# Start of an attention block on 8 cores: table loads behind the first weights, no PSUM clear, finer items and another order

### What does this kernel compute?

```python
# x: (32, 16, 16, 256) float32
x = x + L0(group_norm(x))          # 32 groups; window attention 8x8, shift 4, 16 heads, cosine q and k
                                   # logits + 16*sigmoid(bias), bias = relu(coords @ w1.T + b1) @ w2.T gathered
t = tokens(x)
t = t + causal_attention(ln(t))    # 256 tokens an image, 16 heads of 16
t = t + experts(ln(t))             # 8 experts, softmax gates, top 2 kept, gates not renormalised
```

```python
def _gn(v, G=32, eps=1e-05):
    g = v.reshape(B_, H_, W_, G, C_ // G)
    m = jnp.mean(g, axis=(1, 2, 4), keepdims=True)
    s = jnp.var(g, axis=(1, 2, 4), keepdims=True)
    return ((g - m) / jnp.sqrt(s + eps)).reshape(v.shape)
```

### Which lines change?

- The loads of the bias network's inputs (5, from GpSimd's queue) and of the two identities (2, from ScalarE's queue) are issued by SyncE, behind the first two weight chunks and the second pair's x.
- The four PSUM buffers are no longer cleared by VectorE.
- P1 is split into P1a and P1b on ScalarE, and the normalisation itself (G2n) is split off from the seed of its square root (G2b), so that they have places of their own.
- TensorE, ScalarE and VectorE have another order, and the fill products another distribution (56 large ones before, 48 after). On VectorE G2b.0 stands ahead of P1a.0 and G3x.0 ahead of G1.1.
- TensorE's wait for the bfloat16 identity stands at the fill products and at G4q, no longer at G3a to G3d.

```diff
--- before.py
+++ after.py
@@ -83,28 +83,28 @@
 
 ORDER = {engine: [(name, int(pair)) for name, pair in (item.split(".") for item in order.split())] for engine, order in {
 "tensor": """
-        G2a.0 G2b.0 G2a.1 G2b.1 T1.0 G3a.0 T2.0 G3b.0 G3c.0 G3d.0 G3a.1 G3b.1 G3c.1 T3.0 G4q.0 G4k.0 T4.0 G3d.1 M0.0
-        M1.0 M2.0 M3.0 T6.0 Mr.0 Ws0.0 Ws1.0 Ws2.0 Wv0.0 Wv1.0 Ws3.0 Wt0.0 G4q.1 G4k.1 Wv2.0 Wt1.0 M0.1 Wv3.0 Wt2.0
-        Wt3.0 M1.1 M2.1 WOt.0 M3.1 WOp.0 Mr.1 Ws0.1 Ws1.1 L1t.0 L2.0 LM1a.0 Wv0.1 Wv1.1 Wt0.1 LM1b.0 Ws2.1 Wt1.1 Ws3.1
-        LM1c.0 Wv2.1 LM2a.0 Wv3.1 Wt2.1 Wt3.1 LM2b.0 LM1r.0 WOt.1 LM2c.0 WOp.1 S10.0 S11.0 S12.0 V10.0 V11.0 LM2r.0
...
+        G2a.0 G2b.0 T1.0 G3a.0 G2a.1 T2.0 G2b.1 G3b.0 G3c.0 G3d.0 G3a.1 G3b.1 T3.0 T4.0 G4q.0 G4k.0 G3c.1 M0.0 M1.0 M2.0
+        M3.0 T6.0 Mr.0 G3d.1 Ws0.0 Ws1.0 Ws2.0 Wv0.0 Wv1.0 Ws3.0 Wt0.0 G4q.1 G4k.1 M0.1 M1.1 Wv2.0 M2.1 M3.1 Wv3.0 Wt1.0
+        Wt2.0 Mr.1 Wt3.0 Ws0.1 WOt.0 Ws1.1 WOp.0 Wv0.1 Wv1.1 Ws2.1 Ws3.1 L1t.0 Wt0.1 Wt1.1 L2.0 LM1a.0 Wv2.1 LM1b.0
+        Wv3.1 Wt2.1 Wt3.1 LM1c.0 WOt.1 LM2a.0 WOp.1 LM1r.0 S10.0 S11.0 S12.0 V10.0 V11.0 S13.0 L1t.1 V12.0 LM2b.0 V13.0
...
     """,
     "scalar": """
-        P1.0 G2b.0 G2b.1 T2.0 P2.0 G3a.0 G3b.0 G3c.0 G3d.0 G3n.0 G3a.1 T2x.0 G3b.1 G3c.1 G4q.0 G4k.0 G3d.1 Mr.0 Ws0.0
-        Ws1.0 G3n.1 Ws2.0 Wv0.0 Wv1.0 Ws3.0 G4q.1 G4k.1 Wv2.0 Wv3.0 P3.0 WOt.0 Mr.1 L1n.0 Ws0.1 Ws1.1 L1t.0 P4.0 L2.0
-        Wv0.1 Wv1.1 Ws2.1 Ws3.1 Wv2.1 Wv3.1 WOt.1 LM1r.0 S10.0 L1n.1 S11.0 S12.0 LM2r.0 L1t.1 S13.0 L2.1 Q1a.0 Q1b.0
-        S20.0 S21.0 S22.0 S23.0 Q2a.0 Q2b.0 LM1r.1 S10.1 LOt.0 S11.1 S12.1 E1n.0 S13.1 E1a.0 Q1a.1 Q1b.1 LM2r.1 E1b.0
...
+        P1a.0 G2b.0 P1b.0 G2n.0 G3a.0 T2.0 P2.0 G2b.1 G2n.1 G3b.0 G3c.0 G3d.0 T2x.0 G3n.0 G3a.1 G3b.1 G4q.0 G4k.0 G3c.1
+        P3.0 Mr.0 G3d.1 Ws0.0 Ws1.0 G3n.1 Ws2.0 Wv0.0 Wv1.0 Ws3.0 G4q.1 G4k.1 Wv2.0 Wv3.0 Mr.1 Ws0.1 WOt.0 Ws1.1 Wv0.1
+        Wv1.1 L1n.0 Ws2.1 Ws3.1 L1t.0 P4.0 L2.0 Wv2.1 Wv3.1 WOt.1 LM1r.0 S10.0 S11.0 L1n.1 S12.0 S13.0 L1t.1 Q1a.0 Q1b.0
+        L2.1 LM2r.0 S20.0 S21.0 S22.0 S23.0 Q2a.0 Q2b.0 LM1r.1 LOt.0 S10.1 S11.1 E1n.0 S12.1 Q1a.1 S13.1 LM2r.1 E1a.0
...
     """,
     "vector": """
-        G1.0 G2a.0 P1a.0 P1b.0 G2b.0 G1.1 G2a.1 G3x.0 G2b.1 T1.0 G3x.1 T0.0 T2.0 G3a.0 G3b.0 G3c.0 G3d.0 G3s.0 G3n.0
-        T3.0 G3a.1 G3b.1 G3c.1 G4b.0 T4.0 M0.0 M1.0 M2.0 M3.0 T5.0 G3d.1 G3s.1 Ws0.0 Ws1.0 G3n.1 Ws2.0 Wt0.0 G4b.1 Ws3.0
-        Wt1.0 M0.1 Wt2.0 Wt3.0 M1.1 M2.1 WOt.0 M3.1 WOp.0 L1n.0 L1t.0 Ws0.1 Ws1.1 L2.0 LM1a.0 Wt0.1 LM1b.0 Wt1.1 Ws2.1
-        Ws3.1 LM1c.0 LM2a.0 Wt2.1 Wt3.1 LM2b.0 WOt.1 LM2c.0 WOp.1 L1n.1 L1t.1 L2.1 LM1a.1 LM1b.1 LT1y.0 LM1c.1 LT2y.0
...
+        G1.0 G2a.0 G2b.0 P1a.0 P1b.0 G3x.0 G1.1 T1.0 G2a.1 G3a.0 G2b.1 T0.0 T2.0 G3x.1 G3b.0 G3c.0 G3d.0 G3s.0 G3n.0
+        T3.0 G3a.1 G4b.0 G3b.1 T4.0 M0.0 M1.0 M2.0 M3.0 T5.0 G3c.1 G3d.1 G3s.1 Ws0.0 Ws1.0 G3n.1 Wt0.0 Ws2.0 G4b.1 Ws3.0
+        M0.1 M1.1 M2.1 M3.1 Wt1.0 Wt2.0 Wt3.0 Ws0.1 WOt.0 Ws1.1 WOp.0 L1n.0 L1t.0 Ws2.1 Wt0.1 Wt1.1 Ws3.1 L2.0 LM1a.0
+        LM1b.0 Wt2.1 Wt3.1 LM1c.0 WOt.1 LM2a.0 WOp.1 L1n.1 L1t.1 LM2b.0 LM2c.0 L2.1 LM1a.1 LT1y.0 LM1b.1 LM1c.1 LM2a.1
...
         X3.0 E1a.1 X4.0 X5.0 X6.0 E1c.1 X0.1 X7.0 E2l.1 E2y.1 X1.1 X2.1 X3.1 X4.1 X5.1 X6.1 X7.1
     """,
     "gpsimd": """
@@ -123,7 +123,7 @@
 BIAS, LOW = 64, 96
 
 
-FILL = {("G2b", 0): 2, ("G2a", 1): 15, ("G2b", 1): 5, ("M1", 0): 3, ("M3", 0): 3, ("Ws0", 0): 1, ("Ws2", 0): 2, ("Ws3", 0): 2, ("Wt1", 0): 8, ("M2", 1): 3, ("Ws0", 1): 8, ("L1t", 0): 5, ("L2", 0): 4, ("LM1c", 0): 4, ("LM2a", 0): 2, ("Ws2", 1): 3, ("Wt1", 1): 1, ("WOt", 1): 2, ("S23", 0): 2, ("LM1c", 1): 2, ("S13", 1): 1}
+FILL = {("T1", 0): 12, ("T2", 0): 3, ("M1", 0): 4, ("M2", 0): 3, ("Ws0", 0): 2, ("G4q", 1): 4, ("M0", 1): 5, ("M1", 1): 4, ("M2", 1): 1, ("WOt", 0): 3, ("L1t", 0): 3, ("LM1b", 0): 3, ("Ws3", 1): 1, ("LM2c", 0): 1, ("S12", 0): 1, ("S21", 0): 6, ("S22", 0): 2, ("LM1c", 1): 1, ("LM2a", 1): 4}
 USES = {"G3a": 1, "G3b": 1, "G3c": 1, "G3d": 1, "T1": 1, "T2": 1, "T3": 1, "T4": 1, "T6": 1, "G4q": 1,
         "M0": 2, "M1": 2, "M2": 2, "M3": 2, "Ws0": 2, "Ws1": 2, "Ws2": 2, "Ws3": 2, "Wt0": 1, "Wt1": 1, "Wt2": 1, "Wt3": 1,
         "WOt": 1, "WOp": 1, "L1t": 1, "L2": 3, "LM1a": 2, "LM1b": 2, "LM1c": 2, "LM2a": 2, "LM2b": 2, "LM2c": 2,
@@ -166,7 +166,7 @@
 
 
     "gn_mean": dict(G1=4), "gn_dev": dict(G2a=1), "gn_seed": dict(G2b=1), "gn_scale": dict(G2b=1),
-    "gn_norm": dict(G2b=4), "xparts": dict(G3x=4), "x_half": {f"X{n}": 1 for n in range(8)},
+    "gn_norm": dict(G2n=4), "xparts": dict(G3x=4), "x_half": {f"X{n}": 1 for n in range(8)},
 
 
     "qk_sq": dict(G3a=1, G3b=1, G3c=1, G3d=1), "qk_ss": dict(G3s=1), "qk_seed": dict(G3n=1), "qk_unit": dict(G3n=2),
@@ -362,6 +362,11 @@
             for n, (k, (a, b)) in enumerate(W_CHUNKS):
                 if n == 2:
                     sp.dma_start(gn_c[1], x_chan[1].rearrange("c p t -> p c t")).then_inc(DMA["xchan_loaded"][1], 16)
+                    for dst, src in ((coords, c_coords), (w1, cpb_w1), (b1, cpb_b1), (w2, cpb_w2),
+                                     (scale_b[:], logit_scale.partition_broadcast(P))):
+                        sp.dma_start(dst, src).then_inc(cpb_loaded, 16)
+                    sp.dma_start(ident[:], c_ident).then_inc(ident_loaded, 16)
+                    sp.dma_start(identb[:], c_identb).then_inc(identb_loaded, 16)
                     for dst, src in ((bv_c[:], bv), (bo_b[BIAS:P], bo.partition_broadcast(P - BIAS)), (side[:], c_side), (reg_q[:], c_reg_q),
                                      (reg_k[:], c_reg_k), (pick[:], c_pick), (keep[:], c_keep)):
                         sp.dma_start(dst, src).then_inc(consts_loaded, 16)
@@ -395,10 +400,6 @@
 
         @block.gpsimd
         def _(pool):
-
-            for dst, src in ((coords, c_coords), (w1, cpb_w1), (b1, cpb_b1), (w2, cpb_w2),
-                             (scale_b[:], logit_scale.partition_broadcast(P))):
-                pool.dma_start(dst, src).then_inc(cpb_loaded, 16)
 
             for b in lv:
                 pool.memset(b[:, :, :, DH:VW], 1.0).then_inc(cv_ready, 1)
@@ -442,8 +443,6 @@
         @block.scalar
         def _(act):
             act.dma_start(avg[:], c_avg).then_inc(avg_loaded, 16)
-            act.dma_start(identb[:], c_identb).then_inc(identb_loaded, 16)
-            act.dma_start(ident[:], c_ident).then_inc(ident_loaded, 16)
             act.preload_act_table_set("natural_log_exp_and_others")
             def split_weights(chunks):
 
@@ -464,7 +463,9 @@
                 act.activation(dst, mid, ACT.Exp, scale=-0.5).then_inc(S[seed], 1)
 
             def run(phase, i):
-                if phase in ("P1", "P2", "P3", "P4"):
+                if phase in ("P1a", "P1b"):
+                    split_weights(("ab".index(phase[2]),))
+                if phase in ("P2", "P3", "P4"):
 
                     n = 2 * (int(phase[1]) - 1)
                     split_weights((n, n + 1))
@@ -489,6 +490,8 @@
 
                     b, c = BUF["G2b", i, 0]
                     rsqrt_seed(1, "G2b", i, free[b], c + 1, "gn_seed", sm[i][:, 2], sm[i][:, 3], sm[i][:, 4])
+                if phase == "G2n":
+
                     wait(act, S["gn_scale"], at("gn_scale", "G2b", i, 1))
                     for n in (0, 2, 1, 3):
                         x = gn_c[i][:, n // 2, 256 * (n % 2):256 * (n % 2) + 256]
@@ -676,9 +679,6 @@
         @block.vector
         def _(v):
 
-            for bank in pb:
-                v.memset(bank[:], 0.0)
-
             v.memset(eb[:], 0.0).then_inc(pads_ready, 1)
             v.memset(bias[0:BIAS].bitcast(F32), 0.0).then_inc(pads_ready, 1)
             v.memset(halves[0:BIAS].bitcast(F32), 0.0).then_inc(pads_ready, 1)
@@ -819,7 +819,7 @@
 
                     for img in range(2):
                         own = slice(256 * img, 256 * img + 256)
-                        wait(v, S["gn_norm"], at("gn_norm", "G2b", i, 2 * img + 2))
+                        wait(v, S["gn_norm"], at("gn_norm", "G2n", i, 2 * img + 2))
                         v.tensor_copy(s_h[i][:, :, own], gn_c[i][:, :, own]).then_inc(S["xparts"], 1)
                         wait(v, S["xparts"], at("xparts", "G3x", i, 2 * img + 1))
                         v.tensor_tensor(s_l[i][:, :, own], gn_c[i][:, :, own], s_h[i][:, :, own].bitcast(F32),
@@ -1048,11 +1048,12 @@
 
                 n = FILL.get((phase, i), 0)
                 for _ in range(n):
-                    if phase in ("G2a", "G2b", "T1", "T2"):
+                    if phase in ("G2a", "G2b", "T1", "T2", "G3a"):
                         pe.wait_ge(avg_loaded, 16)
                         pe.wait_ge(pads_ready, 1)
                         pe.matmul(pb[b][:, 0:P], avg[:], avg[:], start=True, stop=True)
                         continue
+                    pe.wait_ge(identb_loaded, 16)
                     pe.matmul(pb[b][:, 0:512], identb[:], identb[:].unsqueeze(1).to_broadcast([P, 4, P]), start=True, stop=True)
 
             def to_channels(phase, i, src):
@@ -1188,7 +1190,6 @@
 
```

(37 more changed lines are left out.)

### Where does the old version spend its time?

The page is one execution under the profiler, slowest core; times in us unless marked ns, Lnnn a source line. Parts: engine busy times, 40 slices in busy tenths (PEclk is TensorE's granted clock), DMA queues, the critical chain, the costliest instruction groups (busy, mean ns, idle before and its releaser), DMA issues.

```text
span 241.2 us, 7781 instructions; the slowest of 8 cores (235.9 to 241.2 us)
## 1 busy us (share of the span) xinstructions
PE 215.5 (89%) x3424; PEld 163.8 (68%) x3424; DVE 174.5 (72%) x372; ACT 102.2 (42%) x192; POOL 26.2 (11%) x42
## 2 busy tenths in 40 slices
PE   0698999974989989978999898999799999999994
PEld 0696889743868668546778565674566898687883
DVE  7577877897479686999833824798424888888884
ACT  2245878254672694422575355727454202100000
POOL 5000200000019069400000000000000000000000
PEclk9999889999799999999999979999869999999999
DMA  5999000033000000000000000000000000100010
GB/s 128 265 289 327 14 1 0 5 93 89 3 3 3 3 3 3 4 5 3 0 5 0 0 3 3 4 3 3 3 0 3 1 24 0 38 5 24 22 43 22
DMA packets 6256, 8.73 MB, mean 36 GB/s; under 512 B 1492, under 2 KB 4944, under 8 KB 5968
## 3 DMA queue, kind: packets, MB, share of 16 engines
q1 hardware_dynamic: 5632, 8.07, 11.3%
q10 hardware_dynamic: 432, 0.16, 0.4%
q0 software_dynamic: 160, 0.02, 0.1%
HBM read 7.20 MB, written 1.05 MB: 34 GB/s over the span
## 4 chain that ended last, share of the span: by engine, by line
PE 74%; DVE 13%; ACT 7%; issue 5%; ACTq 0%; DVEq 0%
PE p L1035 38%; PE p L1462 4%; DVE lm L955 4%; PE p L1480 4%; PE p L1056 3%; PE p L1054 3%; PE p L1089 3%; ACT split_buf L612 2%; PE p L1396 2%; PE p L1492 2%; PE p L1458 2%; PE p L1447 2%; DVE p L680 2%; PE p L1412 1%; PE p L1425 1%
## 5 line engine op out<-in xcount | busy, mean ns | idle before, releaser
L739 DVE SCALAR_TENSOR_TENSOR res<-p,gates,res 128x256 f32<-128x256 f32 x64 | 30.6, 483 | 9.9 <-PE p L1035 7.4
L955 DVE TENSOR_REDUCE lm<-p 128x4 bf16<-128x1024 f32 (+1 forms) x24 | 28.1, 1218 | 11.0 <-PE p L1308 10.8
L612 ACT ACTIVATE split_buf<-p 128x768 f32<-128x768 f32 x32 | 24.2, 807 | 27.2 <-PE p L1462 24.4
L1035 PE MATMUL p<-w_h 128*128 128x512 f32 x64 | 25.6, 399 | 0.0
L1035 PE MATMUL p<-w_h,s_h 128*128 128x256 f32 (+1 forms) x80 | 25.2, 315 | 0.1
L1035 PE MATMUL p<-w_h,w_l 128*128 128x512 f32 x64 | 25.0, 391 | 0.0
L1035 PE MATMUL p<-w_l,w_h 128*128 128x512 f32 x64 | 25.0, 391 | 0.0
L1035 PE MATMUL p<-w_h,s_l 128*128 128x256 f32 (+1 forms) x80 | 24.7, 308 | 0.0
L1035 PE MATMUL p<-w_l,s_h 128*128 128x256 f32 (+1 forms) x80 | 24.7, 308 | 0.0
L414 POOL TENSOR_TENSOR w_l<-w_raw,w_h 128x256 fp32r<-128x256 f32 x26 | 19.7, 790 | 27.3 <-ACT w_h L457 27.1
L1035 PEld LDWEIGHTS p<-w_h,s_h 128*128 128x128 f32 x80 | 15.5, 194 | 2.2 <-issue 1.1
(11 more groups left out here) (209 smaller groups left out, 409.9 us busy)
## 6 DMA issues: line engine op xcount, KB each, us to landing
w_raw<-in_w_all SPq DMA_DIRECT2D x2, 1024.0 KB, 12.2
w_raw<-in_w_all SPq DMA_DIRECT2D x2, 512.0 KB, 8.8
res<-in_x_nat SPq DMA_DIRECT2D x2, 512.0 KB, 5.1
out<-res SPq DMA_DIRECT2D x8, 128.0 KB, 1.7
w_raw<-in_w_all SPq DMA_DIRECT2D x2, 384.0 KB, 8.6
ow<-in_x_chan SPq DMA_DIRECT2D x2, 256.0 KB, 4.5
ring<-in_x_chan SPq DMA_DIRECT2D x1, 512.0 KB, 10.4
w_raw<-in_w_all SPq DMA_DIRECT2D x2, 128.0 KB, 5.9
```

What stands on the lines that cost most here:

```text
L612: act.activation(ring_l[:, 2 * (m % 2) + s], pb[b][:].rearrange("p (h c) -> p h c", h=2)[:, :, 0:384], ACT.Exp).then_inc(free[b], 1)
L739: v.scalar_tensor_tensor(res[i][:, t, :], pb[b][:, D * k:D * k + D], gates[i][:, 4, t, e:e + 1], res[i][:, t, :], ALU.mult, ALU.add).then_ ...
L955: v.tensor_reduce(dst, src, AX.X, ALU.max).then_inc(free[b], 1)
L1035: o = pe.matmul(dst, lhs[a](k), rhs[b](k), start=first and n == 0, stop=n == len(terms) - 1, skip_group_check=not first)
```

### What were the times without the change?

| | before |
|---|---|
| median of 3 runs | 242.89 us |
| profiled execution | 243.23 us |
| span of its slowest core (6) | 241.2 us |
| spans of the 8 cores | 235.9 to 241.2 us |
| granted TensorE clock, mean by core | 0.958 to 0.986 |
| TensorE (PE) busy | 215.5 us (89%) |
| VectorE (DVE) busy | 174.5 us (72%) |
| ScalarE (ACT) busy | 102.2 us (42%) |
| GpSimd (POOL) busy | 26.2 us (11%) |

### Faster or slower?

The kernel now needs 6.5% more time.

| | before | after |
|---|---|---|
| median | 242.85 us (242.13 to 243.34, 5 runs) | 259.14 us (257.72 to 261.06, 5 runs) |
| ratio to before | | 1.0653, 95% interval 1.0608 to 1.0697 |
| profiled execution, its spans | 243.23 us, 235.9 to 241.2 us | 257.72 us, 237.4 to 255.9 us |

The account below looks back on a forecast made before the run. TensorE, with most of the chain ending last (74%), was taken as the bound, its start held by the first group norm. Next tile -2.6, fill products -0.5, loads and later order +0.5 gave -2.6: 240.3 us, range 237.2 to 243.2.

Parts of the forecast that it names:

- The order of waits at the start: Start, TensorE waiting for the first group norm: normalisation 2.3 us sooner, first projection 3.8 us sooner, next tile -2.6 us.
- This gain should be passed on: From the next tile TensorE ran 13.88 us without a break, so the -2.6 us there should reach the kernel's end.
- strongest way to slower: Late tables and weights delay the second pair's normalisation, new order opens 1.5 us of attention waits: 244.4 us; slower overall 0.13.
- Fill products: TensorE's large fill products, 56 falling to 48 at 0.27 us each: 0.5 us saved, since most stand in waits.
- the charge for the loads: Seven table loads ahead of later weights on one queue, together with the later stages' new order: 0.5 us lost.

### Why was the prediction wrong?

The prediction was 240.3 us, 2.6 us less than before; the kernel took 259.14 us, 16.3 us more than the 242.85 us of before.

**The main cause.** On most cores TensorE's clock changed from 1.00 to 0.81 of full speed within the 48 products for q, k and v of the first pair's causal attention, 4.9 to 7.7 us behind their start (on the 22 held cores that were traced), and stayed there to the end; such a core is called held here. From the start of these products a held core took 161.7 us, a core that kept its clock 145.5 us in the same execution, and the slowest core is the time. In two comparisons the kernel after had this on 34 of 44 pairs of cores (16 of 20 and 18 of 24), and at least one pair in each of its 11 runs; the kernel before on none of 88. With only 16 of the 48 products kept and nothing else in the code changed, none of 48 pairs was held and the kernel took 242.15 us.

**The order of waits at the start: it came as forecast.** The prediction had the first normalisation at 12.2 us, the first projection near 15 and the next tile near 19.5. They came at 11.08, 15.13 and 19.19 on a core that was not held, against 14.54, 18.77 and 22.19 before. Only the first is off, by 1.1 us to the good side. The gain of 3.0 us at the next tile was forecast as 2.6.

**"This gain should be passed on": the step that failed.** The prediction took the 2.6 us as won for the whole kernel, because TensorE ran 13.88 us without a break from there on. No term of its sum stands for TensorE's clock, so everything behind was supposed to keep its price. It did not, in two ways.

- Without any hold the gain was already gone. Twelve cores of after that kept their clock had a mean span of 238.7 us, the cores of before beside them 237.5. From 44 to 76 us the granted clock was 0.79 and 0.80 on a core of after, 1.00 and 0.90 on a core of before: TensorE was idle for 8.5 of these 32 us, against 5.5, and was at half clock for some 13 us (16 x 0.21 / 0.5 + 16 x 0.20 / 0.5), against 3. Over all eight cores and from 44 to 92 us the means are 17.8 and 6.1 us. An estimate from these two: 11.7 us more at half the clock cost up to 5.9 us of TensorE's work at full clock, enough to use up a gain of 3.0 us. Each half of the change brought a part of it: with the new start and the old order behind it the mean is 10.6 us, with the old start and the new order 12.5 and 11.4. Neither half shows a gain. Cores without a hold had a mean span of 239.7 us with the new start and the old order, against 238.7 of before beside them; with the old start and the new order 239.2 against 238.7 and, on another chip, 239.0 against 238.5; with the old order and only the loads and the PSUM clear changed 238.8 against 238.7. That the clock is what took the gain, and not new waits, was not tested by a run of its own.
- Then the hold came on top, 16 us, which the prediction did not have among its risks. Its strongest way to slower was late tables and new waits, 244.4 us.

**Fill products and the charge for the loads.** The fill products were counted as 0.5 us saved for 8 fewer. On the four cores of after that were not held the 48 that are left took 13.7 to 14.9 us, on the slowest core of before the 56 took 15.3 us, which is 0.4 to 1.6 us more, so the size of that term fits there; on the slowest core of after, which was held, they took 16.0 us. With 24 more of them, cores without a hold had a mean span of 243.1 us, about 4 us more than after. The moved loads were charged with part of 0.5 us. With them and the old order the run without a hold took 241.9 us, and 7 of 24 pairs were held against 6 of 28 of before, so neither a gain nor a cause of the hold can be seen in them.

**The level of 0.81.** The granted clock of core 1 of after is 0.81 in every stretch behind the 48 products. A short stay has the same level and took in one die: in the profiled execution of before, cores 4 to 7, die 1 in the view by cores, were all at 0.81 from about 94 to 99 us, at the end of the same 48 products and behind them, and came back, while cores 0 to 3 stayed at 1.00 through the same products. The long stay differs from it in three points: held cores come in pairs, not in dies (cores 0, 1, 4 and 5 in the profiled execution); all eight cores of the kernel before run the same 48 products, and in 17 runs of one comparison none was held to the end; and the hold lasts through the causal attention, whose products are small (16*128 by 16x256 and 128*17 by 128x256 on core 1 of after), to the end of the kernel. What sets the level is not shown.

**Why it is frequent in one kernel and not in the other: open in part.**

- GpSimd's work beside the block is not it: moved behind the block, 15 of 24 pairs were still held (258.38 us), and on one traced core the 0.81 began at about 101.3 us, ahead of GpSimd's work (102.86 us).
- The new order behind the start, with its longer time at half clock shortly ahead of the block (a mean of 8.4 us from 68 to 92 us in after, none in before), is not enough: with the old start 2 of 20 and 3 of 48 pairs were held, before 6 of 28 and 3 of 68 beside it. So the new start seems to be needed. The kernel after itself did not run on those two chips, so this rests on comparisons with before, and on the second chip with after plus 24 fill products (8 of 32).
- The new start alone is not settled: with the old order behind it 10 of 24 pairs were held, before 6 of 28 on that chip.
- More fill products in the middle gave 2 of 16 and 8 of 32, rarer than after, but on other chips. They took away only part of the time at half clock between 68 and 92 us (5.9 and 6.4 us for 8.4), so whether the low clock ahead of the 48 products bears on the hold stays open.

How the start of a core, its first 44 us, bears on what happens at 99 us is not explained. That the cores come to the block more nearly at one time is a thought that no run tested.

### What carries over to other kernels?

The 3.0 us won here ahead of a busy TensorE were gone at the end of the cores that were not held (238.7 us against 237.5), with 17.8 us at half clock in place of 6.1, and the held cores lost 16 us more; so read the granted clock by stretch and by core before any chain of waits. When a kernel on eight cores changes by several per cent, look at the spans of all cores first: cores 1 and 6 of after run the same instructions in the same order, and from the block on took 161.7 us at 0.81 and 145.5 us at 1.00. The change bears on how often the lower clock comes (34 of 44 pairs here, none of 88 before). How often a pair is held differs from chip to chip (before: 0 of 68, 3 of 68 and 6 of 28), so count it over many runs, and against the kernel before on the same chip.

### What did the runs show of the hardware?

The clock of 0.81 does not always stay. In the profiled execution of the kernel before, cores 4 to 7, die 1 in the view by cores, had it twice at the same time, from about 27 to 39 us and from about 94 to 99 us, and came back to 1.00. Two stretches of it, on core 4 in the first projections and on core 6 at the end of the 48 products of the causal attention and behind them:

```profile
22.00:36.00 14.00, 14.00 (x77) 12.27 (x78) 11.24 (x18) 11.21 (x28) 1.87 (x2) 0.88 0.11 31
```
```profile
92.00:98.00 6.00, 5.69 (x207) 4.42 (x206) 4.63 (x6) 2.58 (x8) 6.00 (x10) 0.89 0.01 3
```

TensorE was busy all through the first of them (14.00 of 14 us). The means of 0.88 and 0.89 stand for some 9 us (14 x 0.12 / 0.19) and 3.5 us (6 x 0.11 / 0.19) at 0.81, not for half clock: in stretches of 1 us core 4 reads 0.81 from 27 to 38 us, core 6 from 27 to 38 us and from 95 to 98 us. So in this execution of before the 0.81 came at the end of the same 48 products, 8.0 to 8.9 us behind their start, and left again after 4.1 to 4.3 us; in after it came 4.9 to 7.7 us behind that start. What decides between a few microseconds and the rest of the kernel is not known.

Some gaps of TensorE end without any wait of the program that the profile shows. On core 6 of after it stopped in the middle of 32 products (timeline):

```profile
84.51 0.59 PE L1397 MATMUL p<-q_side,keys 32*64 32x128 f32 x19
86.91 0.47 PE L1397 MATMUL p<-q_side,keys 32*64 32x128 f32 x13 [1.80 <-issue]
```

The queues of the stretch from 84 to 88 us show a single transfer, of instructions:

```profile
q8 instruction: 1, 0.02, 1.7%
```

The same is seen at 69.6 us (1.95 us), and at 49.2 us, beside 1 MB of x, for 3.3 us. Before has such a gap too, 3.21 us at 55.5 us on core 6, beside the same 1 MB. That the gaps come from the transfer was not tested.
